# A two-layer attention and feed-forward kernel: biases of the first keys and values as one-row products, and another order of the work around them

### Which function is being tuned?

```python
Q = audio @ Wq.T + bq;  K = video @ Wk.T + bk;  V = video @ Wv.T + bv   # audio = layernorm(x), video = context
Q = elu(Q) + 1.0;  K = elu(K) + 1.0
KV = einsum('btd,bte->bde', K, V);  K_sum = K.sum(axis=1)
attn_num = einsum('btd,bde->bte', Q, KV)
attn_out = (attn_num / (Q * K_sum[:, None, :] + EPS_DENOM)) @ Wo.T + bo
x = x + layernorm(audio + attn_out) * gamma + beta
# then: a gated cell stepped over the two batches, its output through Wo/Uo, tanh, added to x
# then: a second attention (16 heads of 8, softmax over the same context, with a mask)
# then: a mixture of 8 experts, the 2 best of each token
```

### What was edited?

1. The biases of keys and values are no longer added by VectorE. One row, `row_kv`, is loaded on one partition, and a product with a row of ones puts it into the bank (`key_value_bias`, L870 of the new kernel) before the keys and values are added to it. ScalarE then takes `relu(-k)` and copies the values; VectorE's `keys_phi` reads the bank.
2. The tails of both batches are in one product: `ctx_rep` alternates the two (batch 0, 1, 0, 1, 0), bank 0 takes batch 0 and both tails, bank 1 batch 1. The values of the second attention have products of their own (`second_values`), after the first `addends`.
3. All keys and both states come ahead of the first `reciprocal`; the second batch's statistics come after the first keys.
4. `k_lo` goes from VectorE to GpSimd, from a second copy `k_full` by ScalarE. `keys_picked` moves behind `gate_constants`, before `project(1)`.
5. GpSimd: the powers of the first LayerNorm come ahead of `sel` and its zeroing (which was VectorE's); L535 is split, two before the powers of the residual and two after the first cell; `v_a` and `v_b` are copies, after the second cell; the low parts of the weights all go into the second attention's rounds.
6. ScalarE: `keys_of(2)` and `keys_of(3)` one place later each; the roundings of the experts' weights are spread over the end of the cell and units 10 and 12, `pick_e` goes to unit 14.
7. Output of the cell: the first batch's product, tanh and transposes now come before the second batch's product; VectorE normalises batch 0 before it adds batch 1.
8. Transfers: `x` of batch 1, the mask and the columns are SyncE's, `x` of batch 1 waits for `wc_s`.

```diff
+            load_x(0)
+            sp.dma_start(row_kv[:], rows[R_BK0:N_ROWS].rearrange("(o n) -> o n", o=1)).then_inc(ld_row_k, 16)
             sp.dma_start(w0_s[:], w_l0).then_inc(ld_w0, 16)
-            sp.dma_start(row[:, 0:R_BK0], rows[0:R_BK0].partition_broadcast(P)).then_inc(ld_row, 16)
+            sp.dma_start(col[:], cols).then_inc(ld_col, 16)
+            sp.wait_ge(ld_wc, 16)
+            load_x(1)
+            sp.dma_start(row[:], rows[0:R_BK0].partition_broadcast(P)).then_inc(ld_row, 16)
...
+            pool.wait_ge(k_hi, 1)
+            pool.wait_ge(k_full_ready, 1)
+            pool.tensor_tensor(k_hl[:, 1], k_full, k_hl[:, 0].bitcast(F32), ALU.subtract).then_inc(k_lo, 1)
+            pool.wait_ge(den_ready, 2)
+            pool.wait_ge(ld_w1, 32)
+            w1_less_first(0)
+            w1_less_first(1)
             rstd_of(LN_R, 0)
             rstd_of(LN_X1, 0)
             rstd_of(LN_R, 1)
             rstd_of(LN_X1, 1)
-            pool.wait_ge(ld_w1, 32)
-            for k in range(4):
-                s = slice(2 * k, 2 * k + 2)
-                pool.tensor_tensor(w1_s[:, s], w1_s[:, s], w1_first[:, s], ALU.subtract).then_inc(w1_based, 1)
+            pool.wait_ge(cell_ready, 1)
+            w1_less_first(2)
+            w1_less_first(3)
...
+            def keys_values(b):
+                act.wait_ge(kv_mm, b + 1)
+                nc.scalar.activation(k0_m[:, KV_OF[b]], halves(b)[:, :, 0], ACT.Relu, scale=-1.0).then_inc(k0_neg, 1)
+                nc.scalar.activation(v0[:, KV_OF[b], 0:P], halves(b)[:, :, 1], ACT.Copy).then_inc(v0_ready, 1)
...
+            copy_out(bank[3][0:E * HC, T - P:T], b1_t[:], k1_mm, 1, b1_ready)
+            copy_out(bank[2][:], v1[:].rearrange("p c d -> p (c d)"), v1_mm, 1, v1_ready)
             act.wait_ge(ld_mask, 16)
...
             keys_of(0)
             keys_of(1)
-            keys_of(2)
             normalise(LN_X1, 0, lambda b, j: x1[:, b, j], z_n, z_ready_act)
             copy_out(bank[6][:], z_f[:, 0], z_tr, 1, z_f_ready)
-            keys_of(3)
+            keys_of(2)
...
+            def key_value_bias(b):
+
+                n = 2 - b
+                pe.wait_ge(ld_row_k, 16)
+                pe.wait_ge(ones_ready, 1)
+                rows_kv = row_kv[:, 0:2 * P].rearrange("p (o d) -> p o d", o=1).broadcast_to([1, n, 2 * P])
+                pe.matmul(bank[b][:, 0:2 * P * n], ones_r[:], rows_kv, start=True, stop=False)
+
+            def keys_values(b):
+
+                last = pe.matmul(bank[b][:, 0:2 * P], ctx_t[:, b, 0:P], wc_s[:, 0:2 * P], start=False, stop=b == 1)
+                if b == 0:
                     pe.wait_ge(ctx_rep_ready, 1)
...
+                    last = pe.matmul(bank[b][:, 2 * P:4 * P], ctx_rep[:, 0:HG].rearrange("p c k -> p (c k)"),
+                                     wc_s[:, 0:2 * P], start=False, stop=True)
+                last.then_inc(kv_mm, 1)
...
             def keys_phi(b):
                 dve.wait_ge(k0_exp, b + 1)
-                dve.scalar_tensor_tensor(out=k0[:, b], in0=k0_b[:, b], scalar=1.0, in1=k0_e[:, b],
-                                         op0=ALU.add, op1=ALU.max).then_inc(k0_ready, 1)
+                dve.wait_ge(v0_ready, b + 1)
+                dve.scalar_tensor_tensor(out=k0[:, KV_OF[b]], in0=halves(b)[:, :, 0], scalar=1.0,
+                                         in1=k0_e[:, KV_OF[b]], op0=ALU.add, op1=ALU.max).then_inc(k0_ready, 1)
...
             for b in range(NB):
                 pe.matmul(bank[b][:], uo_half[:], cell[:, 1], start=False, stop=True).then_inc(h_mm, 1)
-            for b in range(NB):
                 pe.wait_ge(h_act, b + 1)
```

More of the change, by code:

```diff
@@ L150, in two_blocks @@
         mean_rstd = sb("mean_rstd", [P, N_LN, NB, NJ])
[L152 removed]
+        k0 = sb("k0", [P, 2 * NB, P])
         early = sb("early", [P, 3, T])
[L154 to L155 removed]
+        k0_m, k0_e, v1 = (early[:, k].rearrange("p (c d) -> p c d", c=2 * NB) for k in range(3))
+        v0 = sb("v0", [P, KV, P + 1])
         kv0 = sb("kv0", [P, NB, P + 1])
@@ L509, in add_rows @@
                 pool.tensor_tensor(dst[:, b], src[:, b], v, ALU.add).then_inc(done, 1)
+            for b in range(NB):
+                rstd_of(LN_X, b)
+            pool.memset(sel[:].bitcast(F32), 0.0).then_inc(sel_zero, 1)
             pool.wait_ge(sel_zero, 1)
@@ L521, in _ @@
             pool.wait_ge(k_ones, 1)
-            for b in range(NB):
-                rstd_of(LN_X, b)
+            pool.wait_ge(ld_mask, 16)
+            pool.memset(mask_u[:, :, TK:TKP], 1).then_inc(mask_pad, 1)
+            pool.wait_ge(mask_pad, 1)
             pool.wait_ge(ld_row, 16)
@@ L707, in _ @@
                     copy_out(bank[7][:], z_f[:, 1], z_tr, 2, z_f_ready)
-                    for k in range(4):
-                        weight_hi(k)
+                    keys_of(3)
+            for k in range(2):
+                weight_hi(k)
             for b in range(NB):
@@ L939, in _ @@
             gate_constants()
+            keys_picked()
             project(1)
@@ L1332, in _ @@
             ln_apply(LN_X, 0, x_t, a_n, NJ_DVE).then_inc(a_ready, 1)
-            dve.wait_ge(ld_row_k, 16)
-            keys_values(0)
+            keys_phi(0)
+            dve.wait_ge(ld_x[1], 16)
+            ln_stats(LN_X, 1, x_t[:, 1])
+            keys_phi(1)
+            state(0)
+            constants()
             ln_apply(LN_X, 1, x_t, a_n, NJ_DVE).then_inc(a_ready, 1)
-            keys_phi(0)
             queries_phi(0)
-            state(0)
-            keys_values(1)
-            dve.wait_ge(k_hi, 1)
-            dve.scalar_tensor_tensor(out=k_hl[:, 1], in0=bank[5][:, 0:NB * TKP], scalar=bk1_q[:],
-                                     in1=k_hl[:, 0].bitcast(F32), op0=ALU.add, op1=ALU.subtract).then_inc(k_lo, 1)
+            state(1)
             reciprocal(0)
-            keys_phi(1)
             queries_phi(1)
             quotient(0)
-            state(1)
-            reciprocal(1, 0, 4)
+            reciprocal(1)
             dve.wait_ge(ld_row, 16)
```

227 lines of the change are left out of this document (110 added, 117 removed).

### What does the profiler show before the change?

The page is one execution under the profiler, slowest core; times in us unless marked ns, Lnnn a source line. Parts: engine busy times, 40 slices in busy tenths (PEclk is TensorE's granted clock), DMA queues, the critical chain, the costliest instruction groups (busy, mean ns, idle before and its releaser), DMA issues.

```text
span 198.8 us, 2343 instructions
## 1 busy us (share of the span) xinstructions
PE 166.6 (84%) x677; PEld 99.6 (50%) x677; DVE 131.6 (66%) x419; ACT 107.5 (54%) x192; POOL 63.5 (32%) x85
## 2 busy tenths in 40 slices
PE   0887995847955477999999997989999989999993
PEld 0451945313422243856555544435767746676781
DVE  7659797968145537887768687465676975637551
ACT  2385692635308551496775645756465446455541
POOL 7405022297771301151222002107252234243310
PEclk9999575585878588599999999999999999999998
DMA  5599500000000000000000000000000000001001
GB/s 190 99 364 253 176 0 2 0 3 2 2 0 0 2 0 0 0 0 3 0 0 0 0 3 2 0 2 3 0 0 0 0 0 3 0 0 53 2 0 53
DMA packets 4704, 6.04 MB, mean 30 GB/s; under 512 B 428, under 2 KB 3412, under 8 KB 4692
## 3 DMA queue, kind: packets, MB, share of 16 engines
q1 hardware_dynamic: 4128, 5.47, 9.2%
q10 hardware_dynamic: 564, 0.43, 0.7%
HBM read 5.37 MB, written 0.52 MB: 30 GB/s over the span
## 4 chain that ended last, share of the span: by engine, by line
PE 62%; DVE 22%; ACT 7%; issue 4%; DMA 2%; POOL 1%; ACTq 0%; DVEq 0%
PE bank L995 5%; PE bank L1027 5%; PE bank L1137 4%; PE bank L1139 3%; PE bank L1138 3%; PE bank L1120 3%; PE bank L1122 3%; PE bank L1121 3%; PE bank L1044 3%; PE bank L833 3%; PE bank L1047 3%; PE bank L946 3%; PE bank L953 2%; PE bank L1106 2%; DVE nmax L1388 2%
## 5 line engine op out<-in xcount | busy, mean ns | idle before, releaser
L1476 DVE SCALAR_TENSOR_TENSOR pair<-bank,pair 128x512 fp32r<-128x512 f32 x32 | 21.6, 690 | 19.0 <-ACT pair L791 18.9
L575 POOL TENSOR_TENSOR pair<-early,pair 128x512 fp32r<-128x512 f32 x16 | 20.5, 1286 | 39.1 <-ACT pair L784 39.1
L1388 DVE TENSOR_REDUCE nmax<-bank 128x2 f32<-128x308 f32 x64 | 27.3, 472 | 8.3 <-PE bank L995 8.1
L759 ACT ACTIVATE prob<-bank 128x512 f32<-128x512 f32 x40 | 22.9, 600 | 9.9 <-PE bank L1027 9.8
L494 POOL TENSOR_TENSOR rstd<-vare,m_half 128x4 f32<-128x4 f32 x10 | 10.4, 1039 | 38.3 <-DVE vare L1197 38.1
L791 ACT ACTIVATE pair<-bank 128x512 fp32r<-128x512 f32 x32 | 18.8, 596 | 6.1 <-PE bank L1122 4.8
L995 PE MATMUL bank<-pair,q_s 97*128 97x308 f32 x64 | 21.1, 396 | 1.1 <-DVE nmax L1388 0.5
L784 ACT ACTIVATE pair<-early 128x512 fp32r<-128x512 f32 x16 | 10.1, 632 | 21.0 <-DVE early L1472 21.0
L505 POOL TENSOR_TENSOR w_l<-w_s,w_h 128x512 fp32r<-128x512 f32 x8 | 10.8, 1351 | 26.0 <-DVE nm_part L1399 25.3
L1027 PE MATMUL bank<-q_s,pair 112*128 112x512 f32 x40 | 18.0, 459 | 0.1
L995 PEld LDWEIGHTS bank<-pair,q_s 97*128 97x128 f32 x64 | 12.6, 210 | 10.3 <-DVE nmax L1388 4.7
(11 more groups left out here) (218 smaller groups left out, 328.5 us busy)
## 6 DMA issues: line engine op xcount, KB each, us to landing
w_s<-in_w SPq DMA_DIRECT2D x1, 1024.0 KB, 7.0
prob<-in_w SPq DMA_DIRECT2D x1, 1024.0 KB, 11.7
x_t<-in_x SPq DMA_DIRECT2D x2, 256.0 KB, 3.3
wf_s<-in_w_ffn SPq DMA_DIRECT2D x1, 512.0 KB, 5.6
row<-in_rows SPq DMA_DIRECT2D x1, 260.0 KB, 4.7
wc_s<-in_w_ctx ACTq DMA_DIRECT2D x1, 256.0 KB, 4.1
out_x<-x SPq DMA_DIRECT2D x1, 256.0 KB, 2.1
out_x<-x SPq DMA_DIRECT2D x2, 128.0 KB, 1.8
```

The costliest lines, as they stand in the source:

```text
L575: pool.tensor_tensor(ec_l[:, n % NEC], ec[:, n % NEC], ec_h[:, n % NEC].bitcast(F32), ALU.subtract).then_inc(ec_lo, 1)
L759: nc.scalar.activation(prob[:, u % NPR], bank[ST[u % 3]][:], ACT.Exp).then_inc(prob_ready, 1)
L1388: dve.tensor_reduce(nmax[:, b, q, j, g:g + 2], item_bank("score", n)[:, 0:2 * TK].rearrange("p (h k) -> p h k", k=TK), AX.X, ALU.max, nega ...
L1476: dve.scalar_tensor_tensor(out=hid_l[:, g % NH], in0=bank[RING[g % 4]][:], scalar=0.0, in1=hid_h[:, g % NH].bitcast(F32), op0=ALU.max, op1 ...
```

### How long did it take before?

| | us |
|---|---|
| median of 3 runs | 200.93 (199.88 to 201.11) |
| the profiled execution | 200.62 |
| its span in the trace | 198.8 |
| TensorE busy | 166.6 (84% of the span) |
| VectorE busy | 131.6 (66%) |
| ScalarE busy | 107.5 (54%) |
| GpSimd busy | 63.5 (32%) |

### What happened to the run time?

The kernel after takes **194.24 us** (median of 4 runs, 193.5 to 195.86), the one before 200.41 beside it (4 runs): ratio 0.97, 95% interval 0.965 to 0.975. The profiled execution after took 193.50 us, the shortest of its four, with a span of 191.4 (before 198.8).

The account below looks back on a forecast made before the run. The path to the second attention's start was taken as the bound, TensorE's later work being unchanged. Terms +1.1 - 3.3 - 0.9 - 0.6 - 0.6 + 0.4 = -3.9 from 200.62 gave 196.7, adjusted to 196.8 us; range 193.2 to 199.7.

Parts of the forecast that it names:

- B: The cell: without GpSimd's work beside them VectorE's operations get cheaper and the clock may stay up; 4.8 us gained.
- C: After the cell: the first batch's output is turned after one product instead of two; -0.6 us.
- A: Stretch up to the cell's input: VectorE's saving passes into a later normalisation by ScalarE; +1.1 us.
- B, the three operations of the first step: First cell step: gate product -0.4, LayerNorm application -1.85, cell sum -1.0 with the subtractions gone; -3.3 us.
- The second step's sum: Second cell step: VectorE's sum falls from 1.63 to 0.74 with the low parts gone; -0.9 us.
- B, the clock: Second step's six products: a shorter TensorE gap may keep the clock up, up to 2.1 us more; -0.6 taken.
- the new wait: Before the cell: ScalarE, after copies and two `keys_of`, is free to normalise at 33.8 against 32.65; +1.1 us.
- the first rival: Before the cell: clock up by 17, `queries(1)` in time, `keys_picked` over by 27; -1.9 for +1.1, 193.8 us; chance 0.17.
- TensorE's queue at half clock: Numerator to `keys_picked` at half clock throughout: +9.5 in place of +1.1, 205.2 us; chance 0.08.
- the cover: Before the cell: GpSimd's `k_lo` and two subtractions end at 26.6, hidden by 0.6 us before the residual's variance.
- Attention: Second attention: ScalarE gets two roundings and `pick_e`, mostly in idle pieces; between 0 and 2.1, +0.4 us taken.
- this company: Before the cell: GpSimd's work beside VectorE's reciprocal costs VectorE nothing (3.34 beside sums, 3.35 without).

Follow-up runs that it names:

- r_after: The kernel after run again, unchanged, as yardstick for the others: 194.88 us, ratio 0.973 to before.
- e1: The kernel after with all four GpSimd subtractions back in their old place, beside the first cell step: 198.5 us, ratio 0.990 to before.
- e2: The kernel before with only the four subtractions moved as in after, two before the residual's power and two after the first cell: 194.61 us, ratio 0.972.
- e9: The kernel before with each of the four subtractions replaced by three GpSimd fills of the same rows: 195.43 us, ratio 0.977.
- e5: The kernel after with the end of the cell in the old order, both state products ahead of the wait for tanh: 194.5 us, ratio 0.971.
- e4: The kernel after with one `keys_of` ahead of the normalisation in place of two: 192.97 us, ratio 0.965 to before.
- e7: The kernel after with `pick_e` and two roundings taken out of the attention and put ahead of its start: 194.56 us, ratio 0.972 to before.
- e6: The kernel before with all of GpSimd's moves, without row products and the first stretch's new order: 193.91 us, ratio 0.966; run again (e6_again) 194.38, ratio 0.966.
- e11: The kernel before with each of the four subtractions replaced by two GpSimd copies in place of the same rows: 197.37 us, ratio 0.984.
- e10: The kernel after with the edits of e4 and e5 together: 192.32 us, ratio 0.961 to before.

### Why was the prediction right, and where it missed?

The direction and the cause were right, the size was too small. 196.8 was forecast, 4.1 below the before of that time; measured were 194.24, 6.2 below the before beside it, and 5.8 in r_after. Both medians lie in the range, 193.2 to 199.7, and both lie below the band of the forecast itself, 195.0 to 198.6. That the sum came as near as it did owes something to luck, since its misses have both signs: B gave 1.4 more than put down, C 1.1 less, and A came out at either end of 2 us. Taken by its own steps:

- **B, the three operations of the first step: -3.3.** 5.38 became 1.99, so -3.4. The second step's sum, -0.9: from the gate's product to the end of the sum 2.40 became 1.42, -1.0. Both right, and e1, e2 and e9 show the cause: the move alone gives the gain, the old place alone takes most of it away, and GpSimd's being busy and writing costs nothing, so that the cost comes with its reading.
- **B, the clock: -0.6. This is the term that was mis-sized.** The text had "up to 2.1 more" for it and took a third. From the end of the first sum to the second step's gate product 8.07 became 6.22: -1.85 in place of -0.6, nearly all of it in the six products that took 4.68 and now 2.84. The clock in 43 to 50 was 0.57 before, 1.00 after. The gates of the first step also took 5.24 and now 4.20 (to the gate product 5.99 and 4.96). That -1.0 was in no term, and it is not safe to count it: with the new order e1 and e5 took 5.46, and with the old order e2 took 2.81. The price of the second step's products goes with TensorE's gap ahead of them in all 13 spans. Ahead of the turn (`bank<-ident,a_n`) TensorE idles 1.2 to 2.2 us in after, r_after, e4 to e7, e6_again and e9 to e11, and the six products behind it take 2.84 in each of the ten; it idles 2.68 in e1 (3.93), 2.74 in e2 (4.05, there for ScalarE's `a_n`) and 3.62 in before (4.68). One gap's length does not foretell the clock everywhere: the turn and the second pair of state products in after ran at the low clock behind gaps of 1.46 and 0.78.
- **A: +1.1.** The step was right in r_after (gates at +1.15, normalisation at 33.95 against the 33.8 put down) and wrong in the profile of after (-1.07), where the second reciprocal ended 2.0 and the picks 1.5 ahead of what was put down. In both, ScalarE's own queue is the last of the waits, which was the new wait of the prediction; e4 takes one of its two `keys_of` away and gains 1.9. What the first rival named was met in part in the profile of after: the clock was up, the second queries were in time, and `keys_picked` ended at 27.74, with A at -1.07 where the rival had -1.9. Which of the two an execution does was not foreseen, and what sets it stays open. The bias row landed at 3.35, earlier than the lowest bound of 3.5, and between 3.56 and 4.05 in the six others; the row products started then and took 2.92 for the 2.6 put down.
- **TensorE's queue at half clock, the rival on the other side: did not come.** The clock was 1.00 in 20 to 27 in after and in r_after; `keys_picked` took 1.57 in place of 2.85. GpSimd's power started 0.1 behind its variance as said; `prob` landed at 22.27 in place of 21.1, and the cover held (in e5 it landed at 23.26, and the subtractions ended at 25.75, just ahead of the power).
- **C: -0.6. Wrong in sign.** It measured +0.46. The term priced the first batch and gave the second slack; but the first score starts 3.75 behind the second batch's query product in after and in e5 alike (62.78 to 66.53, 63.65 to 67.40), and that one comes 13.6 and 12.9 after the cell. e5's order gets 16.63 in place of 17.37; the second batch had no slack. Over all spans the new order of the cell's end has 16.91 to 17.37 (five), the old one 15.41 to 16.91 (eight); in the medians the 0.4 of e5 is not resolved.
- **Attention: +0.4.** The stretch is 0.3 to 0.5 longer than before's, but e7 without the insertions has the same length, e5 and e10 with them have 124.5 and 124.6, and e11 with before's order has 125.0. The number was met and its reason is not borne out; it may be no more than the scatter of single executions.
- The application of the LayerNorm that the casts of `sel` might have slowed cost 0.65: the casts ran at 14.25 to 15.26, it at 13.05. The Trainium skill's rule (SBUF — State Buffer, Who interferes with whom) was thus not put to the test there. Where it was, in the cell, it has the direction right, GpSimd's writing alone doing nothing (e9). That one blocks the other for the whole of its instruction is more than the rows show: between 40.98 and 46.46 in before GpSimd did four subtractions of 1.25 and VectorE an estimated 1.44 us of its operations at their low prices (1.99 less the 0.55 of the last one that came after), 6.4 us of work in 5.5. The forecast's remark that this company costs VectorE nothing holds for the reciprocal that it was read from, which has one input, and not for the cell's operations.

What was removed from VectorE by the row products, and the new order around the reciprocals, gives little by itself: e6 has neither and is level with after. With e4's and e5's mends (e10) they are worth some 1 to 2 us, at the edge of what these runs resolve, and the smaller differences between e10 and e6 (`k_lo`, transfers, the places of ScalarE's roundings) are not told apart from them. The forecast's A had said as much, that VectorE's saving is eaten by the new wait; it seems to be worth something once that wait is cut.

### What carries over to other kernels?

When one operation has two prices in one trace, look first at what the neighbour engine reads beside it, and move that work into a stretch where VectorE has a long one-input operation or waits; here four moved instructions gave the whole gain by the medians. Price a shorter gap ahead of a run of products at both prices that the trace has for them, and read off which gaps it had ahead of each, rather than take a fraction. Compare the parts of a stretch over several executions before a difference is put down to the edit: here three parts of the cell agreed to 0.02 us from kernel to kernel, and the first scattered by 2. When work is put ahead of a normalisation to fill an idle engine, put in no more than the idle time holds: one `keys_of` did, two did not. And when a wait is put between two batches' products to let the first go early, price the second, if what follows needs both.

### What did the hardware show that was not expected?

GpSimd's fills beside VectorE's three two-input operations cost them nothing, its copies 1.26 more in all, its subtractions 3.39. Behind gaps of 1.2 to 2.2 us on TensorE the second step's first six products of 512 columns took 2.84 in ten executions; behind 2.68, 2.74 and 3.62 they took 3.93, 4.05 and 4.68. A reciprocal of 128x512 took 3.34 or 3.35 beside GpSimd's additions, beside its subtractions and without either, and VectorE's fill of 128x1024 took 0.91 beside the subtractions (after) and without them (e1). The first stretch of one and the same program ended at 34.61 in one execution and at 36.83 in another, with medians 0.6 apart.
